# Two layers of attention and feed-forward: q/k stacks sent on four semaphores, and a values block weighed at 230 instead of 60 in the plan

## The chip, the cores and the metric

The kernel runs on one core of a Trainium2 chip. The metric is the device time of one launch in microseconds (us), the median of several runs.

## The reference

The input x has 4 sequences of 1024 tokens of width 256. Two layers follow each other; each normalises x and adds an attention and a feed-forward part to it. Cut to what matters:

```python
x = L0_attn_x                                     # (4, 1024, 256)
xn = _layernorm(x)
x = x + _L0_attn_ref(xn, ...) + _L0_ffn_ref(xn, ...)   # rotary causal attention; 32 gated low-rank slots, top 2
xn = _layernorm(x)
x = x + _L1_attn_ref(xn, ...) + _L1_ffn_ref(xn, ...)   # attention with scores * mask; sign-quantised linear
# both attentions: 16 heads of 16, softmax(scores) @ V
```

## The kernel before

The work is eight **stages**: stage k is one sequence in one layer, in the order sequences 0 and 1 in layer 0, the same in layer 1, then sequences 2 and 3. A stage takes its sixteen heads in four **groups** g of four. Below, (k, g) is a group of a stage.

The scores need almost float precision from bf16 multiplies. So q and k are split into three bf16 parts each (first_part and second_part on ScalarE, first_rest and third_part on GpSimd, into the tile `parts`), and six products of parts are summed by one matmul over 96 rows. The 96 rows are the **stacks** QS and KS. A stack is filled from `parts` by twelve DMA transfers of 256 KB, six into QS and six into KS, for one half of the heads (`ot`): send_stack, L492 to L501, issued by SyncE. It waits for the parts, and from stage 1 on until the scores of stage k-1 have read that half: `st_full.upto(k - 1, (2 * ot + 2) * NEX)`. So the stack of (k, ot 0) is released by the last scores of group (k-1, 1), and that of (k, ot 1) by the last scores of (k-1, 3). All twelve transfers are issued one behind the other and count on one semaphore, `stacked[ot]`.

The work of a group, by the names of the steps in the plan:

- `max`: 38 units of scores of queries by keys (TensorE L1083, with a mask matmul L1086 on the diagonal), each reduced to row maxima by VectorE (L915).
- `split`, `rows`, `send`: VectorE splits the 32 columns of maxima into three bf16 parts (`nmp`, L928 to L931), TensorE turns them (L1092), VectorE copies them to `nmT` (L938), and ScalarE issues a DMA of 24 KB (L658) that puts them into rows 96 to 98 of QS. The text calls this **the send** of (k, g).
- `st`, `exp`, `pv`: 38 units of scores again, turned, with the maxima taken off by the three extra rows (TensorE L1108, mask L1111; the first of a group waits for its send), exponentials by ScalarE (L673), and 12 blocks of probabilities by values (L1128), four heads side by side: a **values block**.
- `out`, `aT`, `wo`: outputs turned (L1136), divided, turned again (L1144), multiplied by the output weights (L984).

Around this stand the projections (`qk`, `v`), the turning of the tokens (`xT`), the router and slots of layer 0 (`router`, `hU`, `gT`, `ffn`), and the loads and stores of x (L490, L506), which SyncE issues in the same queue as the stacks.

The order of the steps on each engine is not written out: plan() gives each step a cost in ns, a due time and what it waits for, and run_plan() takes again and again the step that can start first, the one due first among equals. What it assumes decides the order alone; when a step runs is decided by semaphores. The two entries that the change touches:

```python
job("sp", ("stack", k, ot), 27000, at(0.2) if ot == 0 else at(0.7), [...] + gone, 3000.0)
job("pe", ("pv", k, g, v), mm(cols, 4) + 60, due, [...], PE_LAG)       # mm = cols * 4 / 2.4 + 16
```

Two other places wait for a stack: first_part (L630, L632), where ScalarE is about to overwrite `parts`, and max_unit (L1080), where TensorE reads the stacks.

Of the kernel before, what the change touches and what calls it, by code (L numbers as in the profile page):

```python
# [15 lines left out]
KC = D // P  # L16
# [14 lines left out]
BANK = 512  # L31
NW = 2 * 2 * KC
W_BANKS, ST_BANKS, PT_SLOTS = 3, 3, 2

# [28 lines left out]
PV_LAST = [max(u for u, e in enumerate(EXPU) if e[:2] == hk) for hk in PVS]  # L65
# [4 lines left out]
def chunk(c):  # L70
    return c % 2, c // 4, c // 2 % 2
# [11 lines left out]
def plan():  # L83
# [4 lines left out]
    def job(eng, step, cost, due, after, lag=60.0):  # L88
        jobs[eng, step] = (cost, due, after, lag)
# [3 lines left out]
    mm = lambda cols, passes: cols * passes / 2.4 + 4 * passes  # L93
# [12 lines left out]
    for k, (b, l) in enumerate(STAGES):  # L106
# [4 lines left out]
        at = lambda f: tp + f * pre  # L111
# [22 lines left out]
        for c in range(NW):  # L134
            kind, ot, hf = chunk(c)
            due = at(0.1 + 0.03 * c) if ot == 0 else at(0.5 + 0.05 * (c - 4))
# [7 lines left out]
            job("pool", ("third", k, c), 1180, due, [("act", ("second", k, c))])  # L144
        for ot in range(KC):
            gone = [("pe", ("st", k - 1, 2 * ot + 1, NEX - 1))] if k else []
            job("sp", ("stack", k, ot), 27000, at(0.2) if ot == 0 else at(0.7),
                [("pool", ("third", k, 4 * ot + 3))] + gone, 3000.0)
        xt = [("act", ("xT", k, i)) for i in range(4)]
        if l == 0:  # L150
# [10 lines left out]
            for n in range(NT):  # L161
                due = at(0.36 + 0.07 * n)
# [27 lines left out]
        for g in range(NG):  # L190
            gs = t0 + g * tg
            for i, (seg, qb, j, n, wd, diag) in enumerate(MAXU):
                due = gs - tg + 0.8 * tg * i / NMX
                job("pe", ("max", k, g, i), mm(n * wd, 1) + 60 * n * diag, due, [("sp", ("stack", k, g // 2))], PE_LAG)
                before = ("rows", k, g - 1) if g else (("rows", k - 1, NG - 1) if k else None)
                job("dve", ("max", k, g, i), dv(n * wd), due, [("pe", ("max", k, g, i))]
                    + ([("dve", ("split",) + before[1:])] if before else []))
            last = [("dve", ("max", k, g, i)) for i in range(NMX)]
            job("dve", ("split", k, g), 1100 + 400 * l, gs - 0.2 * tg, last + ([("dve", before)] if before else [])
                + ([("pool", ("ev", past[-1], g))] if l and past else []))  # L200
            job("pe", ("rows", k, g), 60, -1.0, [("dve", ("split", k, g))], PE_LAG)
            sent = [("act", ("send",) + before[1:])] if before else []
            job("dve", ("rows", k, g), 230, -1.0, [("pe", ("rows", k, g))] + sent)
            gone = [("pe", ("st", k - 1, g, NEX - 1))] if k else []
            job("act", ("send", k, g), 100, -1.0, [("dve", ("rows", k, g))] + gone, 3500.0)
            if l == 1:
                job("act", ("e", k, g), 200, gs - 0.1 * tg, [("dve", ("split", k, g))])
                used = [("dve", ("out", k, g - 1, t)) for t in range(2)] if g else (
                    [("dve", ("out", past[-1], NG - 1, t)) for t in range(2)] if past else [])
                job("pool", ("ev", k, g), 1150, gs, [("act", ("e", k, g))] + used  # L210
                    + [("dve", ("later", k, n)) for n in range(NT)])
            m = 2 * (k * NG + g)
            for u, (half, kb, j, n, w) in enumerate(EXPU):
                due = gs + tg * u / NEX
                ordinal = (k * NG + g) * NEX + u
                free = []
                if ordinal >= ST_BANKS:
                    o = ordinal - ST_BANKS
                    free = [("act", ("exp", o // NEX // NG, o // NEX % NG, o % NEX))]
                job("pe", ("st", k, g, u), mm(n * w, 1) + 60 * n * (kb >= 4 * half), due, [("act", ("send", k, g))] + free, PE_LAG)  # L220
                v = PVS.index((half, kb))
                free = []
                if u == PV_FIRST[v]:
                    o = (k * NG + g) * NPV + v - PT_SLOTS
                    free = [("pe", ("pv", o // NPV // NG, o // NPV % NG, o % NPV))] if o >= 0 else []
                job("act", ("exp", k, g, u), ac(n * w), due, [("pe", ("st", k, g, u))] + free)
            for v, (half, kb) in enumerate(PVS):
                due = gs + tg * PV_LAST[v] / NEX - 500
                cols = BANK - max(kb - 4 * half, 0) * P
                free = []  # L230
                if kb == 0 and m + half >= 2:
                    o = m + half - 2
                    free = [("act", ("ocopy", o // 2 // NG, o // 2 % NG, o % 2))]
                job("pe", ("pv", k, g, v), mm(cols, 4) + 60, due, [("act", ("exp", k, g, PV_LAST[v]))] + free
                    + ([("dve", ("v", k, i)) for i in range(4)] if g == 0 and v == 0 else []), PE_LAG)
            for t in range(2):
                due = gs + tg * PV_LAST[HALF_END[t]] / NEX
                o = m + t - 2
                free = [("pe", ("out", o // 2 // NG, o // 2 % NG, o % 2))] if o >= 0 else []
                job("act", ("ocopy", k, g, t), ac(512), due - 600, [("pe", ("pv", k, g, HALF_END[t]))] + free)  # L240
                job("pe", ("out", k, g, t), 460, due, [("act", ("ocopy", k, g, t))], PE_LAG)
                gone = [("pe", ("aT", k - 1, 2 * t + i)) for i in range(2)] if k and g == 0 else []
                job("dve", ("out", k, g, t), 1250 + 1000 * l, due, [("pe", ("out", k, g, t))] + gone
                    + ([("pool", ("ev", k, g))] if l else []))
        for i in range(4):
            due = att(1.0) + 400 * i
            job("pe", ("aT", k, i), 460, due, [("dve", ("out", k, NG - 1, i // 2))], PE_LAG)
            o = (k, i - 2) if i > 1 else (k - 1, i + 2)
# [7 lines left out]
    for eng, step in list(jobs):  # L256
        if eng == "pe" and step[0] in W_KINDS:
            cost, due, after, lag = jobs[eng, step]
# [84 lines left out]
def build(nc, a, out):  # L343
    ctx = ExitStack()
    with ctx:
        def sb(name, shape, dt=F32):
            return ctx.enter_context(nc.sbuf_tensor(name, shape, dt))

        def sem(name):
            return ctx.enter_context(nc.semaphore(name))  # L350
# [3 lines left out]
        parts = sb("parts", [P, 3, 2, T], BF16)  # L354
# [77 lines left out]
        normed = Signal(sem("normed"), NT)  # L432
        biased = Signal(sem("biased"))
        part1, rest1, part2, part3 = (Signal(sem(n), NW) for n in ("part1", "rest1", "part2", "part3"))
        stacked = [Signal(sem(f"stacked{o}"), 12, step=16) for o in range(KC)]
        moe_logits = Signal(sem("moe_logits"))
        moe_exp = Signal(sem("moe_exp"))
        suffix_ok = Signal(sem("suffix_ok"), 6)
# [39 lines left out]
        def _(sp):  # L478
# [13 lines left out]
            def send_stack(k, ot):  # L492
                sp.wait_ge(*part3.upto(k, NW // 2 * (ot + 1)))
                sp.wait_ge(*part2.upto(k, NW // 2 * (ot + 1)))
                sp.wait_ge(*part1.upto(k, NW // 2 * (ot + 1)))
                if k:
                    sp.wait_ge(*st_full.upto(k - 1, (2 * ot + 2) * NEX))
                for term in range(len(Q_PARTS)):
                    for stack, kind, which in ((QS, 0, Q_PARTS), (KS, 1, K_PARTS)):
                        sp.dma_start(stack[term * DH:(term + 1) * DH, ot * HC * T:(ot + 1) * HC * T],  # L500
                                     parts[:, which[term], kind, :]).then_inc(stacked[ot].sem, 16)  # L501

            def store(k, h):
                sp.wait_ge(*empty(("wo", k, 2 * h + 1)))
# [106 lines left out]
        def _(act):  # L611
# [14 lines left out]
            def first_part(k, c):  # L626
                kind, ot, hf = chunk(c)
                act.wait_ge(*empty(("qk", k, c)))
                if c == 4:
                    act.wait_ge(*stacked[0].upto(k, 12))  # L630
                if c == 0 and k:
                    act.wait_ge(*stacked[1].upto(k - 1, 12))  # L632
                act.activation(parts[:, 0, kind, hf * BANK:(hf + 1) * BANK], proj[:, c % 2, :], ACT.Copy).then_inc(part1.sem, 1)  # L633

            def second_part(k, c):
# [338 lines left out]
        def _(pe):  # L974
# [101 lines left out]
            def max_unit(k, g, i):  # L1076
                seg, qb, j, n, wd, diag = MAXU[i]
                bank = bank_for(("max", k, g, i))
                if i == 0:
                    pe.wait_ge(*stacked[g // 2].upto(k, 12))  # L1080
                for q in range(n):
                    h = (g * GH + j + q) * T
                    mm = pe.matmul(bank[:, q * wd:(q + 1) * wd], QS[0:KR, h + qb * P:h + (qb + 1) * P],  # L1083
                                   KS[0:KR, h + seg * BANK:h + seg * BANK + wd], start=True, stop=not diag)
                    if diag:
                        mm = pe.matmul(bank[:, (q + 1) * wd - P:(q + 1) * wd], identb[:, :], negmask[:, :], start=False, stop=True)  # L1086
                mm.then_inc(bank_full, 1)
# [120 lines left out]
```

## Time and profile before

| | |
|---|---|
| median of 3 runs | 1730.38 us (1730.19 to 1731.06) |
| the profiled execution | 1736.93 us, of it the span 1735.2 us |
| TensorE clock granted, mean | 0.947 |
| busy share of the span | TensorE 89%, VectorE 69%, ScalarE 46%, GpSimd 14% |
| stacks | 16, of twelve transfers of 256 KB each |
| sends | 32, of 24 KB each |

In the rows, PE is TensorE's matmuls and PEld its weight loads, DVE is VectorE, ACT ScalarE, POOL GpSimd, SPq and ACTq the instructions with which SyncE and ScalarE issue DMAs. A float matmul shows as two matmuls (a values block as eight). Lines are those of the kernel before. PEclk 1.00 is 2.4 GHz, 0.50 is 1.2 GHz. In the rows on DMA, q1 is the queue of SyncE's transfers and q10 that of the sends.

### The profile page before, as it was taken

The page shows a single profiled execution, that of the slowest core. Times are in us where ns is not written, and L with a number is a line of the kernel's source. Part 1 is how long each engine was busy: PE and PEld are TensorE (multiplying, and loading weights), DVE is VectorE, ACT ScalarE, POOL GpSimd, SP SyncE. Part 2 cuts the span into 40 slices and gives each one's busy share as a digit, 9 for nine tenths or more (in the row PEclk, how much of TensorE's full clock was granted, in tenths as well). Part 3 has the DMA queues.
Part 4 walks back from the last instruction along what each step waited for, and adds up shares of the span by engine and source line. Part 5 has one row for each costly group of instructions (what it writes and reads, how often), then busy time and mean ns, then how long its engine had stood idle before and what let it go on. Part 6 is the DMA issues. An engine that isn't in the chain of part 4 may idle for free.

```text
span 1735.2 us, 26902 instructions
## 1 busy us (share of the span) xinstructions
PE 1551.3 (89%) x10398; PEld 807.8 (47%) x10398; DVE 1204.3 (69%) x2674; ACT 803.8 (46%) x1548; POOL 238.6 (14%) x196
## 2 busy tenths in 40 slices
PE   2787995999999999997959989899999998999998
PEld 1444443464445544463424644445444564446444
DVE  7864873767776777778747678676677677776871
ACT  1112443446555555634434456244555554553655
POOL 5221201102021211112011002010211121021000
PEclk9888897999999989998989999899999999999998
DMA  4336033042063206070230341502406150607000
GB/s 165 39 35 74 2 37 38 1 52 24 10 66 45 31 2 74 11 113 1 33 42 1 45 79 15 60 1 30 45 2 74 19 57 2 74 2 98 2 2 25
DMA packets 44095, 66.28 MB, mean 38 GB/s; under 512 B 7328, under 2 KB 18880, under 8 KB 43968
## 3 DMA queue, kind: packets, MB, share of 16 engines
q1 hardware_dynamic: 40800, 63.77, 28.9%
q8 instruction: 83, 1.36, 0.4%
q10 hardware_dynamic: 3168, 0.79, 0.3%
q14 instruction: 44, 0.36, 0.1%
HBM read 9.23 MB, written 4.19 MB: 8 GB/s over the span
## 4 chain that ended last, share of the span: by engine, by line
PE 75%; DVE 13%; DMA 6%; ACT 3%; issue 2%; SPq 1%; POOL 0%; DVEq 0%; ACTq 0%; POOLq 0%
PE WB L984 22%; PE O L1128 16%; PE WB L1083 14%; PE ST L1108 14%; DMA QS<-nmT 5%; PE ST L1111 3%; PE WB L1086 3%; DVE mxa L915 3%; ACT PT L673 2%; DVE rope_b L805 2%; PE WB L1136 1%; DVE mxb L915 1%; PE WB L1009 1%; PE WB L1050 1%; DVE WB L808 1%
## 5 line engine op out<-in xcount | busy, mean ns | idle before, releaser
L673 ACT ACTIVATE PT<-ST 128x512 f32<-128x512 f32 (+1 forms) x1216 | 626.1, 577 | 595.3 <-PE ST L1111 460.1
L915 DVE TENSOR_REDUCE mxa<-WB 128x1 f32<-128x512 f32 (+3 forms) x864 | 537.5, 664 | 161.6 <-PE WB L1086 94.5
L1108 PE MATMUL ST<-QS,KS 99*128 99x512 bf16 (+3 forms) x1536 | 436.3, 337 | 68.0 <-DMA QS<-nmT 53.4
L1083 PE MATMUL WB<-KS,QS 96*128 96x512 bf16 (+3 forms) x1536 | 454.8, 339 | 17.3 <-DVE proj L809 5.6
L1128 PE MATMUL O<-PT,Vaug 128*17 128x512 f32 (+3 forms) x3072 | 323.6, 497 | 5.6 <-ACT PT L673 3.3
L1108 PEld LDWEIGHTS ST<-QS,KS 99*128 99x128 bf16 x1536 | 149.6, 100 | 256.3 <-ACT PT L673 102.2
L1083 PEld LDWEIGHTS WB<-KS,QS 96*128 96x128 bf16 x1536 | 148.9, 100 | 251.4 <-DVE mxa L915 77.6
L915 DVE TENSOR_REDUCE mxb<-WB 128x1 f32<-128x384 f32 (+3 forms) x352 | 210.3, 635 | 24.1 <-PE WB L1086 22.4
L1086 PE MATMUL WB<-negmask,identb 128*128 128x128 bf16 x1024 | 204.4, 226 | 0.0
L1111 PE MATMUL ST<-negmaskT,identb 128*128 128x128 bf16 x1024 | 201.3, 225 | 0.0
L572 POOL TENSOR_TENSOR proj<-proj,parts 128x512 f32<-128x512 f32 x64 | 73.9, 1160 | 597.8 <-ACT parts L633 597.6
L1086 PEld LDWEIGHTS WB<-negmask,identb 128*128 128x128 bf16 x1024 | 103.7, 101 | 28.4 <-issue 14.3
L1111 PEld LDWEIGHTS ST<-negmaskT,identb 128*128 128x128 bf16 x1024 | 103.3, 101 | 13.6 <-issue 2.1
L1128 PEld LDWEIGHTS O<-PT,Vaug 128*17 128x17 f32 x3072 | 52.7, 96 | 111.1 <-ACT PT L673 66.9
L567 POOL TENSOR_TENSOR x<-x,brow 128x2048 f32<-128x2048 f32 x8 | 36.3, 4539 | 373.3 <-DVE xn L784 373.3
L633 ACT ACTIVATE parts<-proj 128x512 bf16<-128x512 f32 x64 | 39.5, 629 | 90.2 <-DVE proj L809 52.4
L579 POOL TENSOR_TENSOR parts<-proj,parts 128x512 bf16<-128x512 f32 x64 | 73.8, 1159 | 41.2 <-ACT parts L638 41.2
L984 PE MATMUL WB<-xT,w_k 128*128 128x512 f32 x128 | 65.8, 638 | 9.5 <-DVE attn L956 4.3
L805 DVE SCALAR_TENSOR_TENSOR rope_b<-WB,bcol,sin 64x512 f32<-64x512 f32 x64 | 48.0, 750 | 37.3 <-PE WB L984 36.1
L984 PE MATMUL WB<-xT,w_q 128*128 128x512 f32 x128 | 67.8, 655 | 1.5 <-DVE proj L809 1.2
L984 PE MATMUL WB<-w_u,xT 128*128 128x512 f32 x128 | 64.8, 631 | 2.2 <-DVE Vaug L898 1.9
L651 ACT ACTIVATE ghT<-WB 128x512 f32<-128x512 f32 x32 | 19.1, 597 | 93.3 <-PE WB L1050 92.1
(140 smaller groups left out, 1402.9 us busy)
## 6 DMA issues: line engine op xcount, KB each, us to landing
QS<-parts SPq DMA_DIRECT2D x96, 256.0 KB, 13.7
KS<-parts SPq DMA_DIRECT2D x96, 256.0 KB, 15.2
x<-in_x SPq DMA_DIRECT2D x4, 1024.0 KB, 5.5
out<-x SPq DMA_DIRECT2D x8, 512.0 KB, 13.5
QS<-nmT ACTq DMA_DIRECT2D x32, 24.0 KB
w_q<-in_w_q SPq DMA_DIRECT2D x2, 256.0 KB, 6.2
w_k<-in_w_k SPq DMA_DIRECT2D x2, 256.0 KB, 6.1
cos<-in_cos SPq DMA_DIRECT2D x1, 512.0 KB, 5.4
```

Of the source, the lines that this page charges most:

```text
L572: pool.tensor_tensor(proj[:, c % 2, :], proj[:, c % 2, :], parts[:, 0, kind, hf * BANK:(hf + 1) * BANK], ALU.subtract).then_inc(rest1.sem, 1)
L579: pool.tensor_tensor(parts[:, 2, kind, tok], proj[:, c % 2, :], parts[:, 1, kind, tok], ALU.subtract).then_inc(part3.sem, 1)
L633: act.activation(parts[:, 0, kind, hf * BANK:(hf + 1) * BANK], proj[:, c % 2, :], ACT.Copy).then_inc(part1.sem, 1)
L673: act.activation(PT[:, q % PT_SLOTS, j:j + n, 0:wd], src, ACT.Exp, scale=float(SCALE[STAGES[k][1]])).then_inc(exp_done.sem, 1)
L805: ins = dve.scalar_tensor_tensor(rope_b[to:to + P // 2, :], bank[half, :], bcol[half, kind, ot:ot + 1], sin[half, tok], ALU.add, ALU.mult)
L915: dve.tensor_reduce(dst, bank, AX.X, ALU.max).then_inc(emptied, 1)
L984: mm = pe.matmul(dst, lhsT, rhs, start=(i == 0), stop=(i == len(pairs) - 1))
L1083: mm = pe.matmul(bank[:, q * wd:(q + 1) * wd], QS[0:KR, h + qb * P:h + (qb + 1) * P], KS[0:KR, h + seg * BANK:h + seg * BANK + wd], start= ...
L1086: mm = pe.matmul(bank[:, (q + 1) * wd - P:(q + 1) * wd], identb[:, :], negmask[:, :], start=False, stop=True)
L1108: mm = pe.matmul(ST[:, o + i * wd:o + (i + 1) * wd], KS[0:KM, h + kb * P:h + (kb + 1) * P], QS[0:KM, h + q0:h + q0 + wd], start=True, stop ...
L1111: mm = pe.matmul(ST[:, o + i * wd:o + i * wd + P], identb[:, :], negmaskT[:, :], start=False, stop=True)
L1128: mm = pe.matmul(O[32 * j:32 * j + VA, (half + 1) * BANK - cols:(half + 1) * BANK], Vaug[:, kb, h * VA:(h + 1) * VA], PT[:, slot, j, 0:col ...
```

## The change

1. The twelve transfers of a stack take turns on four semaphores. Ahead of each, SyncE waits until the transfer four places before it on the same semaphore has landed (ahead of the first four, the last ones of the stack before), so at most four are under way. ScalarE and TensorE wait for all four semaphores where they waited for one.
2. The plan assumes 28000 ns instead of 27000 for a stack.
3. The plan assumes 230 ns instead of 60 on top of a values block's columns.

```diff
+LANES = 4
...
-            job("sp", ("stack", k, ot), 27000, at(0.2) if ot == 0 else at(0.7),
+            job("sp", ("stack", k, ot), 28000, at(0.2) if ot == 0 else at(0.7),
...
-                job("pe", ("pv", k, g, v), mm(cols, 4) + 60, due, [("act", ("exp", k, g, PV_LAST[v]))] + free
+                job("pe", ("pv", k, g, v), mm(cols, 4) + 230, due, [("act", ("exp", k, g, PV_LAST[v]))] + free
...
-        stacked = [Signal(sem(f"stacked{o}"), 12, step=16) for o in range(KC)]
+        lane = [Signal(sem(f"stack_lane{i}"), 6, step=16) for i in range(LANES)]
...
+                n = 0
                 for term in range(len(Q_PARTS)):
                     for stack, kind, which in ((QS, 0, Q_PARTS), (KS, 1, K_PARTS)):
+                        turn = lane[n % LANES]
+                        if k or ot or n >= LANES:
+                            sp.wait_ge(*turn.upto(k, 3 * ot + n // LANES))
                         sp.dma_start(stack[term * DH:(term + 1) * DH, ot * HC * T:(ot + 1) * HC * T],
-                                     parts[:, which[term], kind, :]).then_inc(stacked[ot].sem, 16)
+                                     parts[:, which[term], kind, :]).then_inc(turn.sem, 16)
+                        n += 1
...
                 if c == 4:
-                    act.wait_ge(*stacked[0].upto(k, 12))
+                    for turn in lane:
+                        act.wait_ge(*turn.upto(k, 3))
                 if c == 0 and k:
-                    act.wait_ge(*stacked[1].upto(k - 1, 12))
+                    for turn in lane:
+                        act.wait_ge(*turn.upto(k, 0))
...
                 if i == 0:
-                    pe.wait_ge(*stacked[g // 2].upto(k, 12))
+                    for turn in lane:
+                        pe.wait_ge(*turn.upto(k, 3 * (g // 2) + 3))
```

SyncE issues the same loads, stacks and stores in the same order. The plan's new numbers move steps on the other engines, mostly scores, maxima and values blocks by a few places. Three places of TensorE's order follow, in each the kernel before first and the changed one second. The changed file has up to 11 more lines ahead of these: L1092 is L1103 there, L1108 is L1119, L1128 is L1139, L1144 is L1155, L984 is L994.

TensorE at the end of group (2, 3), where the maxima of (3, 0) are turned (`WB<-identb,nmp`); the first row ends the last scores of (2, 3), `O<-PT,Vaug` is a values block.

```order
L1111 MATMUL ST<-negmaskT,identb 128x128
L1128 MATMUL O<-PT,Vaug 17x256 x4
L1092 MATMUL WB<-identb,nmp 96x128
L1144 MATMUL WB<-ident,attn 128x128 x4
L1128 MATMUL O<-PT,Vaug 17x128 x4
L1144 MATMUL WB<-ident,attn 128x128 x4
L984 MATMUL WB<-w_v,xT 128x256 x16
```

```order
L1122 MATMUL ST<-negmaskT,identb 128x128
L1103 MATMUL WB<-identb,nmp 96x128
L1139 MATMUL O<-PT,Vaug 17x256 x4
L1155 MATMUL WB<-ident,attn 128x128 x4
L1139 MATMUL O<-PT,Vaug 17x128 x4
L1155 MATMUL WB<-ident,attn 128x128 x4
L994 MATMUL WB<-w_v,xT 128x256 x16
```

The maxima are turned one values block earlier, right behind the scores that release the stack. The same stands at (7, 0).

TensorE in group (1, 2), where the maxima of (1, 3) are turned; `WB<-KS,QS` with its mask is a unit of maxima of the next stage, `WB<-xT,w_q` and `WB<-xT,w_k` are projections of it.

```order
L1083 MATMUL WB<-KS,QS 128x256
L1086 MATMUL WB<-negmask,identb 128x128
L1092 MATMUL WB<-identb,nmp 96x128
L1108 MATMUL ST<-QS,KS 128x256
L1111 MATMUL ST<-negmaskT,identb 128x128
```

```order
L1094 MATMUL WB<-KS,QS 128x256
L1097 MATMUL WB<-negmask,identb 128x128
L994 MATMUL WB<-xT,w_q 128x512 x2
L1103 MATMUL WB<-identb,nmp 96x128
L994 MATMUL WB<-xT,w_k 128x512 x2
L1119 MATMUL ST<-QS,KS 128x384
```

A projection now stands ahead of the turning. The same at (5, 3).

TensorE ahead of the first scores of (1, 0), `ST<-QS,KS 128x512`; the first row ends the last scores of (0, 3).

```order
L1111 MATMUL ST<-negmaskT,identb 128x128
L1128 MATMUL O<-PT,Vaug 17x256 x4
L1144 MATMUL WB<-ident,attn 128x128 x4
L1128 MATMUL O<-PT,Vaug 17x128 x4
L1144 MATMUL WB<-ident,attn 128x128 x4
L984 MATMUL WB<-w_v,xT 128x256 x16
L1136 MATMUL WB<-ident,OT 128x128 x4
L1108 MATMUL ST<-QS,KS 128x512
```

```order
L1122 MATMUL ST<-negmaskT,identb 128x128
L1139 MATMUL O<-PT,Vaug 17x256 x4
L994 MATMUL WB<-w_o,attnT 128x256 x4
L1139 MATMUL O<-PT,Vaug 17x128 x4
L1119 MATMUL ST<-QS,KS 128x512
L1122 MATMUL ST<-negmaskT,identb 128x128
L994 MATMUL WB<-w_v,xT 128x256 x16
```

The values projection (16 matmuls) has moved from ahead of the first scores to behind them. The turning of the maxima has moved too: before, it stood one unit of scores ahead of the end of (0, 3); now two units and a values block stand between, and a turning of `attn` where it was not already ahead. The values projection has moved in the same way at (2, 0), (5, 0) and (6, 0).

## Rows read from the trace of the kernel before

**Rows 1.** Page, part 1: busy us and share of the span of each engine.

```profile
PE 1551.3 (89%) x10398; PEld 807.8 (47%) x10398; DVE 1204.3 (69%) x2674; ACT 803.8 (46%) x1548; POOL 238.6 (14%) x196
```

**Rows 2.** Waits of TensorE, whole span: us in total, times, longest us.

```profile
PE ST L1108 <- DMA QS<-nmT: 53.4, 8, 18.1
...
PE WB L1092 <- DVE nmp L931: 3.0, 2, 1.5
```

**Rows 3.** Chain in order of time, whole span: start us, us, what; the sends.

```profile
146.20 13.31 DMA QS<-nmT
...
255.16 22.03 DMA QS<-nmT
...
734.62 9.94 DMA QS<-nmT
...
865.80 20.30 DMA QS<-nmT
...
1099.96 9.46 DMA QS<-nmT
...
1688.68 2.73 DMA QS<-nmT
```

**Rows 4.** Timeline, 240 to 285 us: start us, us, engine, line, instruction [idle before].

```profile
246.41 0.55 SPq L500 DMA_DIRECT2D QS<-parts  x1
...
253.53 0.62 SPq L500 DMA_DIRECT2D KS<-parts  x1
...
277.24 0.61 PE L1108 MATMUL ST<-QS,KS 99*128 99x512 bf16 x1 [18.07 <-DMA QS<-nmT]
```

**Rows 5.** Line L500, the stack's transfers issued from 246 to 256 us.

```profile
DMA to landing us min/median/max: 4.5/13.7/23.5
```

**Rows 6.** DMA queues, 255.2 to 266.3 us: packets, MB, share of 16 engines.

```profile
q1 hardware_dynamic: 693, 1.26, 107.9%
```

**Rows 7.** DMA queues, 266.3 to 276 us.

```profile
q10 hardware_dynamic: 99, 0.02, 3.1%
```

**Rows 8.** DMA queues, 549.4 to 551.2 us.

```profile
q10 hardware_dynamic: 99, 0.02, 21.2%
```

**Rows 9.** Waits of TensorE, 730 to 746 us.

```profile
PE ST L1108 <- DMA QS<-nmT: 1.6, 1, 1.6
```

**Rows 10.** Chain in order of time, 730 to 830 us.

```profile
734.15 0.20 PE WB L1092
...
745.06 3.51 PE WB L984 x16
748.57 0.44 PE WB L1144 x4
...
755.53 0.98 PE O L1128 x8
...
759.36 0.77 PE O L1128 x8
...
763.85 0.56 PE O L1128 x8
```

**Rows 11.** Groups by line, whole span: the matmuls behind the stack's wait.

```profile
L1083 PE MATMUL WB<-KS,QS 96*128 96x512 bf16 (+3 forms) x1536 | 454.8, 339 | 17.3 <-DVE proj L809 5.6 <-DVE attn L956 5.3 <-DVE mxa L915 3.7
```

**Rows 12.** Timeline of SyncE's queue, 745 to 770 us.

```profile
749.32 5.33 SPq L506 DMA_DIRECT2D out<-x  x2
767.29 0.38 SPq L490 DMA_DIRECT2D x<-in_x  x1
```

**Rows 13.** Timeline of VectorE, 777.8 to 782 us.

```profile
777.93 2.70 DVE L746 BATCH_NORM_STATS2 stats<-x 128x6 f32<-128x256 f32 x8
```

**Rows 14.** Page, part 6: loads of x: count, KB each, median us to landing.

```profile
x<-in_x SPq DMA_DIRECT2D x4, 1024.0 KB, 5.5
```

**Rows 15.** Line L500, whole span: who waited for the stacks' transfers.

```profile
  ACT parts L633: 3.7, 3
```

**Rows 16.** Busy us by stretch around the wait: engines, PEclk, DMA share, GB/s.

```profile
277.20:282.00 4.80, 4.76 (x21) 2.98 (x22) 0.75 (x2) 2.58 (x5) 0.00 (x0) 0.50 0.00 0
```

## The prediction

> **What bounds the kernel now.** I read the page first. TensorE is busy for 89% of the span, more than any other engine [rows 1], so I looked at what it waits for. The list of its waits has one entry far above the rest: the first scores of a group wait for the send of their maxima, 53.4 us in 8 waits, the longest 18.1 us [rows 2]. The rest is short and scattered.
>
> The chain of waits then shows when these sends are slow. With nothing else on the DMA engines a send takes 2.73 us from its issue to the matmul it releases (at 1688.68). The others in the chain take 9.46 to 22.03 us [rows 3], and all of these are issued while a stack is under way; the piece of 9.94 us comes a second time in stage 7, at 1568.26.
>
> The timeline of the worst one shows how that comes about. SyncE issues the twelve transfers of the stack from 246.41 to 253.53; the send is issued at 255.16, behind all of them, and its scores start at 277.24, after 18.07 us in which TensorE does nothing [rows 3, 4]. The transfers of this stack land 4.5 us (the first) to 23.5 us (the last) after their issue [rows 5]. The last is issued 7.12 us after the first, so eleven landings take 7.12 + 23.5 - 4.5 = 26.1 us: **2.37 us a transfer**, one after the other. The queues tell the rest. From 255.2 to 266.3 us there are 693 packets of the stack and none of the send [rows 6]; its 99 packets all go out from 266.3 to 276 [rows 7], while the last of the stack still moves. So the 22.0 us are three pieces: 11.1 us without a packet, which is 4.7 transfers at 2.37; 9.7 us in which its packets alternate with the stack's; and 1.2 us from the last packet to the matmul.
>
> **The change, part by part.**
>
> *Sends in mid-stack.* There are two, 22.03 and 20.30 us [rows 3]; in the changed order the steps from the turning of the maxima to the first scores are the same in both groups, so the wait of TensorE moves one for one with the send. At most four transfers are now ahead. I take 3.5 on average, since a place is empty from a landing to the next issue: 3.5 x 2.37 = 8.3 us without a packet. The alternating piece is the uncertain one. Where a send was issued when a stack had only begun, its 99 packets went out inside 1.8 us [rows 8], because little of the stack was queued; with a stack queued deep it was 9.7. With four under way the queue is shallow but refilled at each landing, so neither row is nearer, and I take the middle, 5.7. With the 1.2 at the end a send takes 15.2 us. Gain: 22.0 - 15.2 = 6.8 and 20.3 - 15.2 = 5.1, together **11.9**. The bounds: three ahead and no alternating, 7.1 + 1.8 + 1.2 = 10.1, gains 22.1; four ahead and full alternating, 9.5 + 9.7 + 1.2 = 20.4, gains 1.6.
>
> What the rows show here is a wait of 11.1 us ahead of the first packet [rows 6]. The Trainium skill, "DMA: Bandwidth & Descriptors", section "Queues, rings and completion order", says that a DMA engine takes turns between the queues it has work for, packet by packet. The second piece agrees with that, the first does not; by the rule alone the send at 255.16 would have taken some 11 us, not 22, and a limit on the other queue would give nothing.
>
> *Sends late in a stack.* Those at 146.20 and 1099.96 [rows 3] find about five and about three transfers left, and still do: 0. A gain of a transfer at the first, 2.4, is the bound.
>
> *Sends at a stack's start.* At (3, 0) and (7, 0) two transfers were ahead, and TensorE waited 1.6 us [rows 9], twice. The maxima are now turned ahead of a values block of 0.56 us [rows 10] and the send goes out behind one transfer. I expect both waits gone: **3.2**, bound 0.
>
> *The turning at (1, 3) and (5, 3).* TensorE waited 1.5 us there each, 3.0 in all [rows 2]. A projection now stands ahead of it, and one half of two output projections, the same number of multiplies, takes 3.51 / 2 = 1.75 us [rows 10]. That fills the wait: **3.0**, bound 0.
>
> *More waits.* TensorE has three semaphores more to look at, once a stack, 48 in all. No row shows what one costs. TensorE's idle time ahead of these matmuls is 17.3 us in the span, of which the named causes explain 14.6 [rows 11]; if all of the other 2.7 came from the 16 waits that stand there now, 48 more cost 8.1, if none did, nothing. As the 2.7 spread over 1536 matmuls, I take a quarter, **-2**. ScalarE's 45 more are beside its idle time (busy 46%) [rows 1].
>
> *SyncE.* It now stays with a stack until its eighth transfer has landed, 4.5 + 7 x 2.37 = 21 us after the first issue instead of some 8. Behind it stand stores. The two from 749.32 on [rows 12], in the middle of the stack released at about 734 [rows 10], would be issued at about 755. They lie behind the stack's data in the same queue either way, and the load of x behind them, issued at 767.29, has until 777.93, when VectorE reads it without having waited [rows 12, 13]: at 5.5 us a load [rows 14], 5 us of slack. Cost 0; beyond the slack, one for one.
>
> *The stack itself.* One transfer alone needs 4.5 us from issue to landing, and 2.37 of that is moving. Three others, 7.1 us of work, cover its successor's 4.5. I expect the same length. This matters, since ScalarE already waits three times for a stack, 3.7 us [rows 15].
>
> *The plan's weights.* They shift scores, maxima and values blocks by a few places. A block of 512 columns takes 0.98 us [rows 10]; the plan had 929 ns and has 1099, so neither is nearer by much. TensorE's own work is unchanged and few of its waits lie in these stretches: 0, and +-8 for the range, which is five places that move by the 1.5 us of those above.
>
> *The clock.* It was granted at 0.50 for 4.8 us after the long wait [rows 16], with TensorE busy throughout. Waits of 10 us and more leave that as it is: 0.
>
> **Sum.** 11.9 + 3.2 + 3.0 - 2 = 16.1 us. Against the profiled execution, 1736.93, that is 1720.8; this execution is 6.55 above the median of the runs, and against the median, 1730.38, it is **1714.3**.
>
> **Rivals.**
>
> 1. *The limit moves nothing in mid-stack*: the small packets take turns and the empty 11 us have another cause than the transfers queued ahead. For it: the packets that do alternate [rows 7]. Against it: the 1.8 us of a send at a stack's start [rows 8], where little was ahead. It leaves 3.2 + 3.0 - 2 = 4.2, so 1726. The page named above would have it so. Chance 0.17.
> 2. *Slower: first scores without cover.* At (1, 0), (2, 0), (5, 0) and (6, 0) the values projection no longer stands between the turning of the maxima and the first scores. What is left is a turning 0.44, two values blocks 0.77 and 0.56, half of 3.51 [rows 10], 3.5 us, and a few units of scores. A free send fits: 0.47 from the turning to its issue (734.15 to 734.62) and 2.73 [rows 3, 10]. Should it fall behind the first two transfers, as at 734.62, it takes 10.4, and about 6 show at each of four places: 24, so 1714 + 24 = 1738. It decides by whether VectorE copies the maxima before the stack is released; a values block of 0.77 us and two units of scores are the room. Chance 0.08.
> 3. *Slower: the lanes run dry.* If a landing takes longer than the three transfers beside it, each of the eight waits of a stack adds up to 4.5 - 2.37 = 2.1 us, 17 a stack, and at the three places where ScalarE waits already 51: 1765. Against it: 4.5 is less than 7.1. Chance 0.06.
> 4. *Nothing*: the shifted order costs what the sends gain, 1730. Chance 0.07.
>
> **How the numbers follow.** The forecast has 0.62, with a range of its own of 1703 to 1727. 0.2%, about 3.5 us, is what a measurement can tell here. Rival 1 counts as faster but for 0.04, the rest as named: faster 0.75, same 0.11, slower 0.14. The range goes down to 1698 for the upper bound of the sends with a plan that helps, and up to 1737 for rivals 1 and 4 and most of 2; rival 3 is left out.
>
> **What would show it.** Right: the stack's transfers land within about 12 us of their issue, not 24, with the stack as long as before; the two mid-stack sends take 10 to 20 us; the waits at (3, 0) and (7, 0) and at the turnings of (1, 3) and (5, 3) are gone; TensorE's wait for sends falls from 53 to below 40 us. Wrong: mid-stack sends of 20 us and more, new waits for sends at the first scores of (1, 0), or ScalarE waiting longer for stacks.

## The result and the profile after

The changed kernel takes 1687.99 us (median of 4 runs, 1687.40 to 1694.59), beside 1730.29 us of the kernel before on the same chip. The ratio is 0.9764, its 95% interval 0.9739 to 0.9788: 42 us faster. The prediction was 1714.3, with a range from 1698 to 1737. The direction was right; the size was too small by 26 us, and the range did not hold the time.

The profiled execution took 1687.55 us, 49.4 less than the one of before; 6.6 of these 49.4 are there because the profiled execution of before was that much above the median of its kernel, and no run shows in which rows they lie. Page, part 1, and the waits of TensorE (us in total, times, longest us), to be read beside [rows 1, 2]:

```profile
PE 1541.5 (91%) x10398; PEld 800.2 (47%) x10398; DVE 1196.2 (71%) x2674; ACT 801.4 (48%) x1548; POOL 238.8 (14%) x196
```

```profile
PE ST L1119 <- DMA QS<-nmT: 24.9, 8, 6.0
```

TensorE's wait for sends falls from 53.4 to 24.9 us. Its busy time falls too, from 1551.3 to 1541.5, though it does the same 10398 matmuls. The chain in order of time (start us, us, what) has the same sends as [rows 3]:

```profile
146.77 9.58 DMA QS<-nmT
...
252.37 8.85 DMA QS<-nmT
...
841.28 9.59 DMA QS<-nmT
...
1065.42 9.91 DMA QS<-nmT
```

The two in mid-stack fell from 22.03 to 8.85 and from 20.30 to 9.59 us. The piece of 9.94 us at a stack's start is gone from the chain, at (3, 0) and at (7, 0). The timeline from 244 to 266 us shows the worst of before:

```profile
245.77 0.55 SPq L507 DMA_DIRECT2D QS<-parts  x1
...
247.65 0.60 SPq L507 DMA_DIRECT2D KS<-parts  x1
250.31 0.55 SPq L507 DMA_DIRECT2D QS<-parts  x1
252.58 0.55 SPq L507 DMA_DIRECT2D KS<-parts  x1
...
261.27 0.61 PE L1119 MATMUL ST<-QS,KS 99*128 99x512 bf16 x1 [4.88 <-DMA QS<-nmT]
```

The first four transfers go out together, and each later one some 2.3 us behind the last, as a place falls free. The send is issued at 252.37, and TensorE waits 4.88 us instead of 18.07. Line L507 from 245 to 270 us, and the DMA queues (packets, MB, share of 16 engines) first from 252.3 to 257.4 and then from 257.4 to 259.1 us, as [rows 5 to 7]:

```profile
DMA to landing us min/median/max: 4.5/9.2/11.0
```

```profile
q1 hardware_dynamic: 316, 0.57, 107.1%
```

```profile
q10 hardware_dynamic: 99, 0.02, 22.1%
```

```profile
q1 hardware_dynamic: 85, 0.15, 89.9%
```

For 5.1 us there are only packets of the stack; then all 99 of the send go out within 1.6 us. In this piece they still alternate with the stack's, of which 85 move beside them (the last row, for the same 1.7 us); with nothing else under way 99 packets take 0.5 us (before, from 1690.05 us on). But the piece is 1.6 us long where it was 9.7. The twelfth transfer is issued at 268.13, so that a stack still takes some 30 us from its first issue to its last landing (29.4 to 31.3 us, before 29.6 to 31.4).

The other large change is at the turnings of the maxima. Groups by line and form, whole span (busy us, mean ns | idle before, and what ended it), of before and of after:

```profile
L1092 PE MATMUL WB<-identb,nmp 128*96 128x128 bf16 x32 | 7.9, 248 | 23.5 <-DVE mxa L915 18.4 <-DVE nmp L931 3.0 <-DVE proj L809 2.1
```

```profile
L1103 PE MATMUL WB<-identb,nmp 128*96 128x128 bf16 x32 | 7.6, 237 | 11.6 <-DVE mxa L925 8.2 <-DVE nmp L941 3.0
```

TensorE's waits there (11 before, 32 turnings) fell from 23.5 to 11.6 us. The prediction named 3.0 of the 23.5.

### The profile page after: what moved, and what is told of

It is laid out like the page before. It is cut to its first block, busy times and chain, and to the rows that moved or that the text cites. A ratio compares the mean times of both kernels' runs of the same rounds, so it can differ in the third digit from the quotient of the medians.

```text
span 1685.8 us, 26950 instructions
## 1 busy us (share of the span) xinstructions
PE 1541.5 (91%) x10398; PEld 800.2 (47%) x10398; DVE 1196.2 (71%) x2674; ACT 801.4 (48%) x1548; POOL 238.8 (14%) x196
## 4 chain that ended last, share of the span: by engine, by line
PE 77%; DVE 13%; DMA 3%; ACT 3%; issue 2%; SPq 1%; POOL 0%; DVEq 0%; ACTq 0%; POOLq 0%
PE WB L994 23%; PE O L1139 16%; PE ST L1119 14%; PE WB L1094 14%; PE ST L1122 3%; DMA QS<-nmT 3%; PE WB L1097 3%; DVE mxa L925 3%; DVE rope_b L815 2%; ACT PT L683 2%; PE WB L1147 2%; DVE mxb L925 1%; DVE WB L818 1%; DVE proj L819 1%; PE WB L1019 1%
## 5 line engine op out<-in xcount | busy, mean ns | idle before, releaser
L1119 PE MATMUL ST<-QS,KS 99*128 99x512 bf16 (+3 forms) x1536 | 430.1, 335 | 39.3 <-DMA QS<-nmT 24.9
L1094 PE MATMUL WB<-KS,QS 96*128 96x512 bf16 (+3 forms) x1536 | 444.2, 334 | 22.3 <-DVE proj L819 11.3
L1139 PE MATMUL O<-PT,Vaug 128*17 128x512 f32 (+3 forms) x3072 | 323.9, 496 | 5.4 <-ACT PT L683 3.0
L1119 PEld LDWEIGHTS ST<-QS,KS 99*128 99x128 bf16 x1536 | 148.5, 99 | 230.2 <-ACT PT L683 102.2
L1139 PEld LDWEIGHTS O<-PT,Vaug 128*17 128x17 f32 x3072 | 51.8, 95 | 110.7 <-ACT PT L683 68.9
L994 PE MATMUL WB<-xT,w_k 128*128 128x512 f32 x128 | 65.7, 638 | 6.1 <-DVE Vaug L908 3.0
L994 PE MATMUL WB<-xT,w_q 128*128 128x512 f32 x128 | 66.7, 645 | 1.2 <-DVE proj L819 1.2
L994 PE MATMUL WB<-w_u,xT 128*128 128x512 f32 x128 | 63.2, 618 | 2.5 <-DVE Vaug L908 1.8
L994 PE MATMUL WB<-w_v,ghT 128*128 128x256 f32 x256 | 63.0, 391 | 0.2 <-ACT ghT L661 0.2
```

The source lines that it names most:

```text
L994: mm = pe.matmul(dst, lhsT, rhs, start=(i == 0), stop=(i == len(pairs) - 1))
L1119: mm = pe.matmul(ST[:, o + i * wd:o + (i + 1) * wd], KS[0:KM, h + kb * P:h + (kb + 1) * P], QS[0:KM, h + q0:h + q0 + wd], start=True, stop ...
L1139: mm = pe.matmul(O[32 * j:32 * j + VA, (half + 1) * BANK - cols:(half + 1) * BANK], Vaug[:, kb, h * VA:(h + 1) * VA], PT[:, slot, j, 0:col ...
```

## The experiments

Ratios are to the kernel before on the same chip, with 95% intervals. "Old numbers" are the plan's 27000 and 60.

**The two halves.** lanes_only is the changed kernel with the old numbers (the diff); plan_only is the kernel before, with one semaphore and the new numbers.

```diff
-            job("sp", ("stack", k, ot), 28000, ...
+            job("sp", ("stack", k, ot), 27000, ...
-                job("pe", ("pv", k, g, v), mm(cols, 4) + 230, ...
+                job("pe", ("pv", k, g, v), mm(cols, 4) + 60, ...
```

> The four semaphores with the plan's old numbers, so the order of before. Theory A (the limit alone: shorter sends, and nothing else counts): the two mid-stack sends take about 9 us from issue to scores as in the changed kernel, those at the start of a stack keep their 9.9 us, TensorE's wait for sends falls from 53 to about 30 us and the time is 1688 to 1696. Theory B (limit and order each give a part): the wait for sends falls as much, but the time is about 1706, and the run with the plan's numbers alone has the other 18 us. Theory C (the order gives nearly all): 1720 or more.

> One semaphore for a stack as before, with the plan's new numbers, so the order of the changed kernel. Theory A: 1727 to 1732, the mid-stack sends at 20 us and more. Theory B: about 1712, with the wait for sends above 45 us and ScalarE's and VectorE's waits smaller. Theory C: below 1700.

lanes_only: 0.9878 (0.9837 to 0.9918), 1714.5 us, with a wait for sends of 26.1 us. plan_only: 0.9914 (0.9883 to 0.9945), 1719.9 us, with 50.2 us for sends. This is theory B in kind, each half gains, though each by some 8 us less than it had said. The profile of lanes_only had a granted clock of 0.938 against 0.952 to 0.961 in its other executions, so the kernel ran again:

> The four semaphores with the plan's old numbers once more: its profiled execution had the clock at 0.95 of full speed for most of the first 700 us, which no other profile of this study shows. Without that the sum of its waits, 31.7 us below those of the kernel before, says about 1704 to 1708; if the 1714 comes from the kernel itself, it is 1712 to 1717 again with the same clock.

It took 1711.1 us, ratio 0.9888 (0.9871 to 0.9904), between the two expectations. Below I compare with this run. Its waits at the turnings are still 23.6 us and those of plan_only 11.9, so the turnings belong to the order, and nearly all of the sends to the limit (the two waits at a stack's start, 3.1 us, are gone in plan_only too). The halves make 1.1% and 0.9%, together 2.0 of the 2.4%. TensorE's busy time falls by neither half alone: it is 1549.8 us in lanes_only_again and 1551.7 in plan_only, as before, and 1541.5 in the changed kernel. The runs below add to this: six_lanes, in the changed order, has 1540.6 with slow sends, and lanes_weight230, with the limit and the new weight, has 1552.9.

**How many transfers under way.** The changed kernel with 3, 6, 2 and 1 semaphores in place of 4.

```diff
-LANES = 4
+LANES = 3
```

> The changed kernel with three transfers under way. If a send waits for the transfers issued ahead of it, one fewer makes each send that meets a stack in the middle about 2.4 us shorter (some 6.5 us instead of 9), the first packet comes after 3 to 4 us instead of 5 to 6, TensorE's wait for sends is 16 to 20 us, and the time about 1680, the stack as long as before since 3 x 2.37 = 7.1 us still covers a landing of 4.5. The rival: three don't keep the engines busy; a stack takes over 33 us, and the time is 1690 to 1720.

> The changed kernel with six transfers under way. If the wait ahead of the first packet is by transfers ahead, 2.37 each, it grows to 10 to 11 us; if the alternating begins only beyond some 4.7 transfers, the packets of a send then take 2 to 6 us instead of 1.6, a send about 14 to 17 us, TensorE's wait for sends about 40 us, and the time about 1700. The rival: the length of the backlog is no matter below twelve, and the time stays within 3 us of the changed kernel's.

> The changed kernel with two transfers under way. By the 2.3 us for each transfer of 3, 4 and 6, the first packet of a mid-stack send would come 0.5 us after its issue; a free send needs 1.4, so about 1.5, a send some 4 to 5 us in all, and TensorE's wait for sends 8 to 12 us. For the stack two transfers are 4.7 us of work against a landing of 4.5 and the issue behind it: if that still covers, a stack takes 30 to 32 us and the time is about 1673; if not, a stack takes 34 to 40 us, ScalarE and TensorE wait for it, and the time is 1685 or more.

> The changed kernel with one transfer under way, the far end. A send waits for at most part of one transfer, so TensorE waits 8 to 10 us for sends as with two; but nothing covers a landing of 4.5 us and the next issue, and a stack takes 12 x 4.9 = 59 us instead of 30. If the stack's length matters as the prediction took it (a third rival, lanes that run dry), the time is 1700 or more; if the stacks have 28 us of slack everywhere, it stays near 1671.

| under way | time, us | ratio to before | send at (0, 2), us | wait for sends, us | landing, median us | stack, us |
|---|---|---|---|---|---|---|
| 1 | 1902.8 | 1.0971 (1.0939 to 1.1004) | not in the chain | 3.2 | 4.1 | 50 |
| 2 | 1670.6 | 0.9648 (0.9631 to 0.9665) | 6.36 | 9.0 | 4.6 | 30 to 32 |
| 3 | 1680.4 | 0.9692 (0.9653 to 0.9730) | 6.61 | 15.7 | 6.9 | 29 to 31 |
| 4 (the change) | 1688.0 | 0.9764 (0.9739 to 0.9788) | 8.85 | 24.9 | 9.2 | 29 to 31 |
| 6 | 1707.6 | 0.9842 (0.9813 to 0.9870) | 15.12 | 45.2 | 13.4 | 29 to 31 |
| 12 (plan_only) | 1719.9 | 0.9914 (0.9883 to 0.9945) | 23.10 | 50.2 | 14.5 | 29 to 31 |

The DMA queues of three_lanes from 252.3 to 253.9 us, and of six_lanes from 257.9 to 267.5 and from 267.5 to 271.6 us, where the same send of (0, 2) goes out:

```profile
q10 hardware_dynamic: 99, 0.02, 21.6%
```

```profile
q1 hardware_dynamic: 595, 1.08, 107.6%
```

```profile
q10 hardware_dynamic: 99, 0.02, 9.0%
```

From its issue to its first packet this send needs 2.8 us with three transfers under way, 5.1 with four, 9.7 with six and 11.2 before: **2.3 us for each transfer**, until it levels off short of twelve. (With two it is 2.7 us, no shorter than with three.) Its packets then take 1.4, 1.6, 3.9 and 9.7 us. So in mid-stack the alternating costs little with up to four under way, and grows with what is queued beyond. At a stack's start it can be long with four as well: in lanes_only_again the send of 1539.81, with two transfers ahead and two more issued right behind it, still has its packets spread over 4.1 us. three_lanes and six_lanes came out as the transfers ahead would have it and not as their rivals, with single figures off (six_lanes: 45.2 us of waiting instead of some 40, 1707.6 us instead of some 1700).

With two, the stack is at most some 1 us longer than before and the time the shortest of these; the sends of (0, 2) and (3, 2) took 6.4 and 5.8 us, a little over the 4 to 5 I had expected. With one it takes 50 us, 4.13 us a transfer, and TensorE waits for little of that itself (24.8 us): ScalarE does, and TensorE for ScalarE. Waits of one_lane, whole span:

```profile
ACT parts L643 <- DMA KS<-parts: 212.8, 13, 22.1
...
PE ST L1119 <- ACT PT L683: 129.9, 29, 19.6
```

That is the prediction's third rival, lanes that run dry. It is real, but it sets the time only below two: ScalarE's waits for stacks are 4.1, 5.3, 12.5 and 212.8 us with four, three, two and one under way.

**The order.** Two runs vary the plan's numbers: lanes_weight230 has 27000 and 230, weight115 has 28000 and 115, both with four semaphores.

> The changed kernel with the stack at its old 27000 in the plan and the values block at its new weight. If the values block's weight gives the order its gain, the time is within 4 us of the changed kernel's and TensorE's wait at the turnings is 11 to 13 us; if the stack's number gives it, that wait is above 18 us and the time near that of the four semaphores alone, 1707 to 1714.

It took 1694.2 us, 0.9786 (0.9771 to 0.9801), with 10.5 us at the turnings. So most of the order's gain, 1.0 of the 1.2% that four semaphores show, comes from the values block's number. The stack's shows 4 to 6 us, with intervals that overlap. Page, part 1:

```profile
PE 1552.9 (92%) x10398; PEld 807.9 (48%) x10398; DVE 1198.0 (71%) x2674; ACT 801.8 (47%) x1548; POOL 238.7 (14%) x196
```

TensorE is busy for 3 us more here than in lanes_only_again, and the run is 17 us faster. In the two profiles TensorE's idle time falls from 154.8 to 138.4 us, 13.1 of it at the turnings. This gain of the order is a gain in waits, not in busy time.

> The changed kernel with 115 in place of 230 for a values block, which makes the plan's cost of one of 512 columns the 0.98 us that the trace shows. If the order gains because the plan comes nearer to what the chip does, this gains as much or more: 1680 to 1690, with turnings at 12 us or less. If 230 gains by being too much (it puts scores and maxima ahead of values blocks), this is between: 1695 to 1712.

It took 1682.7 us, 0.9709 (0.9680 to 0.9739): what 230 gains isn't its being too much; the measured cost gains at least as much (the two intervals touch). But its waits at the turnings are 14.8 us and not the 12 or less expected, 3.2 above the changed kernel's. It is ahead elsewhere: the scores wait 8.0 us for exponentials instead of 11.6, and TensorE is busy for 1535.4 us. So the turnings alone do not measure an order. The next run says so more sharply: it is the kernel before, in which only the turnings are given cover (before_turning moves steps of TensorE's order to directly ahead of a turning).

```diff
+for _k in (0, 1, 2, 5, 6):
+    before_turning(_k, 1, ("pv", _k, 0, 10), ("pv", _k, 0, 11))
+for _k in (2, 6):
+    before_turning(_k, 3, ("pv", _k, 2, 10))
+for _k in (1, 5):
+    before_turning(_k, 3, ("st", _k, 2, 36))
```

> The kernel before, with one semaphore and the plan's old numbers; in nine of its 32 turnings of maxima one or two values blocks (at two of them a scores unit) that TensorE had done just ahead of the last three maxima come directly ahead of the turning. Theory T (what the plan's numbers gain, they gain at the turnings): TensorE's wait there falls from 23.5 us to 11 to 14, most of the short stretches at half clock behind them go too, and the time falls by 9 to 18 us against the kernel before. The rival (the turnings are VectorE's pace: what is filled there comes back as a wait of the next maxima): the wait at the turnings falls, that of the maxima's matmuls rises by as much, and the time stays within 4 us of the kernel before.

The waits at the turnings fell to 13.6 us, and the time did not: 1736.1 us, ratio 1.0017 (1.0000 to 1.0034). Groups by line and form, the values blocks of 256 columns:

```profile
L1144 PE MATMUL O<-PT,Vaug 128*17 128x256 f32 x512 | 41.0, 392 | 4.0 <-ACT PT L689 4.0
```

There was no wait in this group before. The moved blocks come sooner after their exponentials than ScalarE delivers, and 4 of the 9.9 us come back there. TensorE's busy time, 1550.5, did not move. So theory T fell; the rival's place was wrong as well, since the maxima's wait stayed (17.0 us). The other 5.9 us are missing in the time of ten runs and not explained; the profiled execution, 1730.63 us, is one of the fastest of the ten.

**The clock.** What remains is that in the changed kernel TensorE's matmuls take less in sum. busy_turnings and busy_full keep TensorE at work where it would wait: in the kernel with four semaphores and the old numbers, the unit of maxima ahead of a turning is computed again (nothing reads the repetitions).

```diff
+AGAIN = {(0, 2, 2): 6, (1, 2, 2): 5, (2, 2, 2): 8, (5, 2, 2): 5, (6, 2, 2): 8, (2, 0, 1): 4, (6, 0, 1): 4}
...
-                for q in range(n):
+                again = AGAIN.get((k, g, i), 0)
+                for q in list(range(n)) * (1 + again):
```

> The four semaphores with the plan's old numbers, in which the last maxima ahead of eight turnings are computed once or twice more in the time in which TensorE would wait for VectorE (eleven units more, some 11 us of work, against 17.6 us of waits there). If the half clock behind these waits is what they cost beyond themselves, the stretches at half clock behind them go, TensorE's other matmuls get shorter by 4 to 8 us in sum, and the time falls to 1702 to 1707. If the clock falls for other reasons, or the added work comes in the way, the time is 1709 or more.

With one or two repetitions (busy_turnings) the waits only fell from 23.6 to 21.2 us, since a repetition is 0.34 us and not the 1 us I had taken. The time was 1706.6 us, 0.9844 (0.9819 to 0.9869), within the first of the two ranges expected, but its profile is 1 us longer than that of lanes_only_again, and the waits were hardly filled: this told little apart.

> As busy_turnings, but with the maxima ahead of seven turnings computed 4 to 8 times more, so that the repeated matmuls (0.34 us for one repetition there, not the 1 us taken) fill nearly all of these waits: 15.0 us of the 23.6 in the kernel with four semaphores and the old numbers. If the half clock behind the waits costs time of its own, the stretches at half clock behind these seven turnings go (some 35 us of 152) and the time falls by 3 to 8 us against the 1711 of that kernel. If it costs nothing that the waits don't, the time is 1707 to 1713; if the repetitions hold VectorE up, more.

It took 1699.1 us, 0.9800 (0.9776 to 0.9824): 12 us less than lanes_only_again, for work that nobody needs, and more than the 3 to 8 us expected. The waits at the turnings fell from 23.6 to 12.5 us. TensorE is busy for 1553.2 us with 40 repetitions; at 0.34 us each, 13.6 us, its other matmuls take 1539.6 by this estimate, 10 us less than in lanes_only_again. Busy time by stretch (from:to us, length, PE busy, PEclk, DMA share, GB/s) around the turnings at (1, 1), (2, 1), (5, 1) and (6, 1), lanes_only_again and then busy_full:

```profile
412.00:428.00 16.00, 13.82 (x94) 0.79 0.01 2
594.00:616.00 22.00, 18.00 (x138) 0.77 0.01 2
...
1234.00:1250.00 16.00, 13.86 (x92) 0.79 0.01 4
...
1418.00:1436.00 18.00, 13.62 (x109) 0.81 0.01 3
```

```profile
412.00:428.00 16.00, 15.04 (x131) 1.00 0.01 3
594.00:616.00 22.00, 20.19 (x185) 1.00 0.01 3
...
1230.00:1246.00 16.00, 15.04 (x131) 1.00 0.01 4
...
1411.00:1429.00 18.00, 16.19 (x138) 0.91 0.01 3
```

A clock of 0.79 is a mean of the two levels, 2.4 GHz and 1.2; behind the first three filled waits it stays at 1.00. At (6, 1) the wait is filled as well (0.20 us instead of 2.92), and the clock still falls once, to 0.91 in the mean. At (2, 3), where the wait of 2.12 us was not filled, it is 0.76 in busy_full. By the mean granted clock, 0.956 and 0.967, some 150 us of the span were at half clock in lanes_only_again and some 112 in busy_full. The matmuls behind such a wait show what that costs, here the same four of OT behind the turning at (2, 1), in lanes_only_again and in busy_full:

```profile
599.46 1.11 PE L1147 MATMUL WB<-ident,OT 128*128 128x128 f32 x4 [0.25 <-DVE mxa L925]
```

```profile
599.04 0.66 PE L1149 MATMUL WB<-ident,OT 128*128 128x128 f32 x4 [0.34 <-DVE mxa L926]
```

So a wait of 2 us can cost more than 2 us here, because TensorE's matmuls behind it are slow. The Trainium skill, "TensorE: Matmul & The Clock Gate", section "HAM oscillation — how this bites in real kernels", tells the same of waits for DMAs: the matmuls behind each wait start cold. The rows of lanes_only_again agree, for waits of 1.7 to 2.9 us for VectorE.

The changed kernel shows the like at (2, 1) and (6, 1). Stretches of before and after:

```profile
612.00:640.00 28.00, 23.99 (x178) 0.82 0.01 1
1448.00:1470.00 22.00, 17.62 (x123) 0.84 0.01 2
```

```profile
590.00:618.00 28.00, 25.47 (x213) 1.00 0.01 2
1406.00:1428.00 22.00, 19.46 (x177) 1.00 0.01 3
```

The wait at each of these turnings fell from 2.9 to 1.5 us, and the clock stays up. But plan_only and lanes_weight230 have the same waits of 1.52 us at both places. Around them, at (2, 1) and (6, 1), first plan_only and then lanes_weight230:

```profile
610.00:638.00 28.00, 26.17 (x210) 0.94 0.01 2
1433.00:1455.00 22.00, 20.05 (x166) 0.84 0.01 2
```

```profile
590.00:618.00 28.00, 25.75 (x202) 0.88 0.01 2
1407.00:1429.00 22.00, 19.50 (x177) 1.00 0.01 3
```

So the clock falls behind a wait of 1.5 us in some places and not in others, and no run shows what decides it. That the change's 9.8 us of busy time come from shorter waits at the turnings is therefore not shown: lanes_weight230 has as little waiting there (10.5 us) and none of the fall. Shown is that filled waits give time back, in busy_full.

**Do they add up?** Two semaphores with the old numbers, and two with 115.

> Two transfers under way with the plan's old numbers. If the order gains on its own and the sends on theirs, the order's 15 to 20 us are missing here too: 1686 to 1692. If the order gains only where sends are slow, it is within 6 us of the 1671 of two transfers with the new numbers.

> Two transfers under way and 115 for a values block. With four under way 115 gained some 8 us on 230, and two gained some 17 us on four; if both hold together the time is about 1663, if the orders differ only in how they meet the sends of four, it stays near 1671.

two_lanes_old_plan: 1683.9 us, 0.9702 (0.9667 to 0.9738), 0.5% behind two semaphores with the new numbers, where four had shown 1.2%. That lies between the two expectations: the order gains without slow sends too, though less. two_lanes_weight115: **1657.6 us, 0.9571 (0.9546 to 0.9596)**, 30 us faster than the changed kernel and the fastest of all; its wait for sends is 7.6 us and TensorE is busy for 1524.7.

## Why the prediction fell short

By the runs, the limit alone gives 1.1%, 19 us, where the sum has 11.9 - 2 = 9.9 for it; the order alone gives 0.9%, 15 us, where the sum has 3.2 + 3.0 = 6.2 and 0 for the plan's weights. So both halves were taken at about half of their worth or less. By terms, between the two profiled executions, in us:

| term of the sum | predicted | measured |
|---|---|---|
| sends in mid-stack | 11.9 | 23.9 (waits of 18.07 and 16.32 became 4.88 and 5.60) |
| sends late in a stack | 0 | 3.3 |
| sends at a stack's start | 3.2 | 3.1 |
| new waits for sends at (2, 1), (6, 1) | none | -1.7 |
| turnings at (1, 3), (5, 3) | 3.0 | 2.7 |
| the other turnings | in "0, +-8" | 9.2 |
| projections, maxima | in "0, +-8" | 2.9 and -5.0 |
| more waits on semaphores | -2 | 0 |
| the clock (TensorE's busy time) | 0 | 9.8 |
| sum | 16.1 | 48.2, of a difference of 49.4 (42.3 between the medians) |

*Sends in mid-stack*: the mechanism was right, its size half of the truth. "The alternating piece is the uncertain one ... I take the middle, 5.7" failed first: with four under way it is 1.6 us, as in the near row [rows 8]. "I take 3.5 on average ... 3.5 x 2.37 = 8.3 us without a packet" failed second: it was 5.1 and 5.7 us. The price of a transfer, 2.37, was right (2.3 in the runs), but a transfer counts as under way from its issue to its landing, and of a lone one's 4.5 us only 2.37 are moving. With four under way not 3.5 are ahead but about 2.3 by this measure. And a send with nothing else under way needs 1.4 us to its first packet too (before, at 1688.68), which the prediction counted as transfers, in its 11.1 us as well: what the transfers add is 3.7 us of the 5.1. The last piece was 2.2 us instead of 1.2. The bound on this term, 22.1, was too low by 1.8.

*Late sends*: "0, bound 2.4" failed at (0, 0), where the wait fell from 9.57 to 5.84 us. The trace has six transfers under way there, one more than the prediction counted, and more than the limit lets queue.

*The plan's weights*: "few of its waits lie in these stretches" failed: the order gave some 9 us more than the 6.2 of the places that the sum names. The list of waits held 18.4 us in 8 waits of the same matmul L1092, ahead of the 3.0 that [rows 2] shows, and I read only the smaller entry. "Neither is nearer by much" was wrong too: of the 980 ns in [rows 10], 929 is 51 off and 1099 is 119. So the plan's cost moved away from the measured one, and the order gained all the same; 115, which gives 984, gains at least as much.

*The clock*: "Waits of 10 us and more leave that as it is: 0" looked at the long waits alone; stretches at half clock follow waits of 2 us as well, and there are many. By the mean granted clock of the two profiles (0.947 and 0.963) the time at half clock fell from some 184 to some 125 us. How much of the 9.8 us is the change's stays open: busy time fell in neither half alone nor in lanes_weight230, and the profiled execution of before was a long one of its kernel.

*More waits*: the 48 looks at semaphores cost nothing that shows. The idle time ahead of the maxima's matmuls is 16.7 us in lanes_only_again, which keeps the order of before, beside 17.3 [rows 11].

The rest held: the stack's length, SyncE (the next load of x, issued at 741.24, is not waited for), and the first scores at (1, 0), (2, 0), (5, 0) and (6, 0), where rival 2 put waits and where there are none. Rival 1, that the limit moves nothing in mid-stack, is refuted by the table of transfers under way. The rule behind it, that a DMA engine takes turns between its queues packet by packet (the Trainium skill, "DMA: Bandwidth & Descriptors", section "Queues, rings and completion order"), describes the second piece; in the first, up to 11 us without a packet of the send, these rows show no turn-taking, and the limit shortens it by 2.3 us for each transfer.

Open is by which steps the order gains, why it gains 0.9% with twelve under way, 1.2% with four and 0.5% with two, and why turnings_only, with 5 us less waiting in its profile, is no faster in ten runs.

## What to carry to other kernels

Here a small transfer on a critical path waited behind the large ones issued ahead of it, though they were on another queue: limit the large ones to as few under way as still cover a landing. Compute that from the trace (landing over moving time, here 4.5 / 2.37, two), and try one fewer and one more. Count a wait of the engine that sets the time at more than its length where the granted clock falls behind it, and read the whole list of waits of an instruction before a change of order is costed at nothing.

## What was not expected of the hardware

Two transfers under way move a stack almost as fast as four or twelve. From the first issue to the last landing this stack takes 31 us with two and 30 with four, while its packets take 59.0% of the 16 engines' time with two (236.9 to 268 us) and 96.5% with four (245.7 to 275.5 us); the same 1728 packets in both:

```profile
q1 hardware_dynamic: 1728, 3.15, 59.0%
```

```profile
q1 hardware_dynamic: 1728, 3.15, 96.5%
```

So the busy share of the DMA engines says little of how near they are to a limit. A packet of the stack takes longer with more under way, while the stack's time stays within 1 us.
